# Attention scores in groups of two units, the self mask of S^T in 64-row parts and that of S on VectorE

### What does this kernel compute?

```python
# three attention layers: causal (L0), self (L1 "sa"), cross (L1 "ca")
scores = jnp.einsum('bhqd,bhkd->bhqk', q, k) / jnp.sqrt(D_K)
scores = jnp.where(mask == 0, -1e9, scores)       # self: mask [B,1,S,S]; cross: [B,1,1,S]
attn = jax.nn.softmax(scores, axis=-1)
out = jnp.einsum('bhqk,bhkd->bhqd', attn, v)      # then @ wo, residual, layer norm
...                                               # causal and cross: feed-forward, layer norm
```

### What does the change do?

Units are taken two at a time, one on each row half, for S^T and for S separately: first the group of two S^T units (masks of both, then scores of both, alternating halves), then the group of two S units. In self items the S^T mask becomes two 64-row matmuls for each unit, and the mask of S leaves TensorE: VectorE's reduction of a 128x512 bank becomes two fused instructions, each of 256 columns, that add the mask and take the minimum of the negated sum. The transposes that prepare the S^T mask go from four to sixteen for each self item. The two halves of each PV block come together, and the steps of the chains move. The functions `unit`, `t_unit` and `s_unit` say which tile and heads a unit holds.

```diff
-    "units_t": (0, 32), "units_s": (0, 32),
-    "pv": [(10, 11), (18, 19), (26, 27), (1, 2)],
-    "turn": (21, 4), "o": 6, "heads": 9, "wo": 13, "stats": 14, "z": 20,
-    "x": 0, "up": (5, 8), "down": (12, 14), "t_stats": 15, "t_z": 23,
-    "mask_q": 10, "mask": 17, "in": 20, "qk": 24, "v": 28,
+    "pv": [17, 21, 2, 5], "turn": (22, 6), "o": 10, "heads": 14, "wo": 18, "stats": 20, "z": 24,
+    "x": 1, "up": (9, 13), "down": (19, 21), "t_add": 22, "t_stats": 24, "t_z": 27,
+    "mask_q": 20, "mask": 27, "in": 24, "qk": 27, "v": 30,
...
+def unit(l, u):
+    group, f = divmod(u, 2)
+    if l != CAUSAL:
+        return group % 2, 4 * (2 * (group // 4) + f) + 2 * (group // 2 % 2), 2
+    quad, v = 2 * (group // 3) + f, group % 3
+    return (1, 4 * quad, 4) if v == 0 else (0, 4 * quad + 2 * (v - 1), 2)
 def t_unit(l, u):
 
-    if l != CAUSAL:
-        return u % 2, 2 * (u // 2), 2, 0
-    quad, v = divmod(u, 3)
-    return (1, 4 * quad, 4, P) if v == 0 else (0, 4 * quad + 2 * (v - 1), 2, 0)
+    tile, h0, heads_n = unit(l, u)
+    return tile, h0, heads_n, P if heads_n == 4 else 0
 
 
 def s_unit(l, u):
 
-
-    if l != CAUSAL:
-        return u % 2, 2 * ((u // 2) ^ 2), 2, TOKENS
-    quad, v = divmod(u, 3)
-    quad ^= 1
-    return (0, 4 * quad, 4, P) if v == 0 else (1, 4 * quad + 2 * (v - 1), 2, TOKENS)
-
-
-def units(n, step, between):
-    first, last = between
-    return [u for u in range(n) if step == first + u * (last - first) // n]
+    tile, h0, heads_n = unit(l, u)
+    return (1 - tile if l == CAUSAL else tile), h0, heads_n, P if heads_n == 4 else TOKENS
+def groups(l, step):
+    n = UNITS[l] // 2
+    return [j for j in range(n) if step == j * STEPS // n]
 
 
 class Signals:
...
-        sm_k = ring("sm_k", RING, [P, TILES, TOKENS], bf16)
+        sm_k = ring("sm_k", RING, [P, TILES, 2, TOKENS], bf16)
...
+        masked = ring("masked", 2, [P, 2, TOKENS])
...
-            def pair(tt, ut, ts, us):
...
+            def beside(n, lists):
+                return [mms[n] for mms in lists if n < len(mms)]
+            def t_group(t, j):
+                l, r, n = layer(t), t % RING, S_BASE[t] + 2 * j
+                half_groups = UNITS[l] // 4
+                if j % half_groups == 0:
+                    pe.wait_ge(max_in[r][j // half_groups], 32 * round_of(t))
+                if j == 0 and l == SELF:
+                    pe.wait_ge(*mask_act.upto(t, "copy"))
+                if n >= 2:
+                    pe.wait_ge(p_ready.sem, n)
+                masks, scores = [], []
+                for f in range(2):
+                    kt, h0, heads_n, q0 = t_unit(l, 2 * j + f)
+                    dst, p0, qs = T_BANK[(n + f) % 2], HALF * f, TOKENS - q0
+                    rows = dst[:, :].rearrange("p (h q) -> p h q", h=heads_n)
                     if l == SELF:
+                        masks.append([(rows[:, :, :], half_ident(p0, part),
+                                       sm_k[r][p0:p0 + HALF, kt, part:part + 1, :]
+                                       .broadcast_to([HALF, heads_n, TOKENS])) for part in range(2)])
                     if l == CAUSAL:
+                        masks.append([(rows[:, :, first:last], half_ident(p0, part),
+                                       causal_k[p0:p0 + HALF, part:part + 1, first:last]
+                                       .broadcast_to([HALF, heads_n, last - first]))
+                                      for part, first, last in ((1, 0, P), (0, 0, HALF))])
+                    scores.append([(dst[:, e * qs:(e + 1) * qs],
+                                    stacks[r][p0:p0 + ROWS_T, slot_of(h0 + e), 1, kt * P:(kt + 1) * P],
+                                    stacks[r][p0:p0 + ROWS_T, slot_of(h0 + e), 0, q0:TOKENS],
+                                    e == heads_n - 1) for e in range(heads_n)])
+                for part in range(2):
+                    for dst, lhs, rhs in beside(part, masks):
+                        nc.tensor.matmul(dst, lhs, rhs, start=(part == 0), stop=False, skip_group_check=True)
+                for e in range(4):
+                    for dst, lhs, rhs, last in beside(e, scores):
+                        mm = nc.tensor.matmul(dst, lhs, rhs, start=(l == CROSS), stop=(l == CROSS or last),
+                                              skip_group_check=(l != CROSS))
+                        if last:
+                            mm.then_inc(t_written.sem, 1)
+            def s_group(t, j):
+                l, r, n = layer(t), t % RING, S_BASE[t] + 2 * j
+                if j == 0:
+                    pe.wait_ge(stacked[r], stacked_by(t))
+                if n >= 2:
+                    pe.wait_ge(s_read.sem, n - 1)
+                masks, scores = [], []
+                for f in range(2):
+                    qt, h0, heads_n, keys = s_unit(l, 2 * j + f)
+                    dst, p0 = S_BANK[(n + f) % 3], HALF * f
...
...
-            def pv(t, i, kt):
+            def pv(t, i):
                 l, r = layer(t), t % RING
-                if kt == 0:
-                    if i == 0:
-                        pe.wait_ge(*prep_dve.upto(t, "v"))
-                        if t > 0:
-                            pe.wait_ge(*o_copied.upto(t - 1, "o"))
-                    pe.wait_ge(*p_ready.upto(t, (i + 1) * UNITS[l] // 4 - 1))
-                q0 = P if (kt == 1 and l == CAUSAL) else 0
-                for g in range(4):
-                    mm = nc.tensor.matmul(
-                        O_BANK[32 * g:32 * g + 32, (i // 2) * TOKENS + q0:(i // 2 + 1) * TOKENS],
-                        v_window(r, kt, 4 * i + g), p_sb[:, kt, 4 * i + g, q0:TOKENS],
-                        start=(i == 0 and kt == 0), stop=(i == 3 and kt == 1), skip_group_check=True)
-                if kt == 1:
-                    mm.then_inc(pv_done.sem, 1)
+                if i == 0:
+                    pe.wait_ge(*prep_dve.upto(t, "v"))
+                    if t > 0:
+                        pe.wait_ge(*o_copied.upto(t - 1, "o"))
+                pe.wait_ge(*p_ready.upto(t, (i // 2 + 1) * UNITS[l] // 2 - 1))
+                for kt in range(TILES):
+                    q0 = P if (kt == 1 and l == CAUSAL) else 0
+                    for g in range(4):
+                        mm = nc.tensor.matmul(
+                            O_BANK[32 * g:32 * g + 32, (i // 2) * TOKENS + q0:(i // 2 + 1) * TOKENS],
+                            v_window(r, kt, 4 * i + g), p_sb[:, kt, 4 * i + g, q0:TOKENS],
+                            start=(i == 0 and kt == 0), stop=(i == 3 and kt == 1), skip_group_check=True)
+                mm.then_inc(pv_done.sem, 1)
...
-                bank_free("tail")
+
+                bank_free("out")
                 pe.wait_ge(*mask_dve.upto(t, "bias"))
-                for kt in range(TILES):
+                for part in range(2 * TILES):
                     for qt in range(TILES):
-                        mm = nc.tensor.transpose(
-                            TAIL_BANK[:, :].bitcast(bf16)[:, kt * TOKENS + qt * P:kt * TOKENS + (qt + 1) * P],
-                            sm_q[t % RING][:, qt, kt * P:(kt + 1) * P], ident_b[:])
+                        for p0 in (0, HALF):
+                            mm = nc.tensor.transpose(
+                                OUT_BANK[p0:p0 + HALF, :].bitcast(bf16)
+                                [:, part * TOKENS + qt * P:part * TOKENS + (qt + 1) * P],
+                                sm_q[t % RING][:, qt, part * HALF:(part + 1) * HALF], ident_b[:])
                 mm.then_inc(mask_pe.sem, 1)
-                last_read["tail"] = mask_act.upto(t, "copy")
+                last_read["out"] = mask_act.upto(t, "copy")
 
...
-                    if exists(t - 1) and s in AT["pv"][3]:
-                        pv(t - 1, 3, AT["pv"][3].index(s))
-                    for i in range(3):
-                        if exists(t) and s in AT["pv"][i]:
-                            pv(t, i, AT["pv"][i].index(s))
+                    for j in groups(layer(t), s) if exists(t) else ():
+                        t_group(t, j)
+                    for j in groups(layer(t + 1), s) if exists(t + 1) else ():
+                        s_group(t + 1, j)
+                    for i in range(4):
+                        owner = t if i < 2 else t - 1
+                        if exists(owner) and s == AT["pv"][i]:
+                            pv(owner, i)
...
-                if t > 0 and u * 4 % UNITS[l] == 0:
-                    act.wait_ge(*pv_done.upto(t - 1, u * 4 // UNITS[l]))
+                if t > 0 and u * 2 % UNITS[l] == 0:
+                    act.wait_ge(*pv_done.upto(t - 1, 1 + u * 4 // UNITS[l]))
...
+                if layer(t) == SELF:
+                    n = S_BASE[t] + u
+                    dve.wait_ge(s_read.sem, n - 1)
+                    for e in range(heads_n):
+                        ins = nc.vector.tensor_tensor_reduce(
+                            masked[n % 2][:, e, :], S_BANK[n % 3][:, e * keys:(e + 1) * keys],
```

(52 more changed lines are left out.)

### What did one profiled run look like?

How to read it: one execution, slowest core, us unless ns; L and a number is a source line. 1 busy time by engine, 2 the same in 40 slices (tenths; PEclk the granted TensorE clock), 3 DMA queues, 4 the chain that set the end, 5 groups by cost and what they waited for, 6 DMA issues and landing times.

```text
span 590.0 us, 12566 instructions
## 1 busy us (share of the span) xinstructions
PE 509.4 (86%) x4752; PEld 252.1 (43%) x4752; DVE 358.5 (61%) x784; ACT 297.4 (50%) x617; POOL 256.6 (43%) x518
## 2 busy tenths in 40 slices
PE   3499899999999999999898898997789888888963
PEld 2254455555555443433333333333344444443443
DVE  5765667766774656556555555567567677666231
ACT  2015555555654455455455545556565665666511
POOL 8313537555743435352333423424454464435431
PEclk9999999999999999999999999999899999999775
DMA  7513231332232030312213022022122312300000
GB/s 234 131 38 75 57 65 41 64 56 55 48 55 64 23 56 20 55 29 49 51 21 56 16 43 51 12 53 50 35 36 50 61 31 51 56 11 12 11 3 15
DMA packets 49754, 28.61 MB, mean 48 GB/s; under 512 B 3472, under 2 KB 49312, under 8 KB 49568
## 3 DMA queue, kind: packets, MB, share of 16 engines
q1 hardware_dynamic: 49696, 27.82, 22.9%
HBM read 7.29 MB, written 1.05 MB: 14 GB/s over the span
## 4 chain that ended last, share of the span: by engine, by line
PE 70%; DVE 12%; ACT 10%; issue 3%; POOL 1%; SPq 1%; DMA 1%; POOLq 0%; ACTq 0%; DVEq 0%
PE bank L494 15%; PE bank L465 14%; PE bank L551 5%; PE bank L414 5%; ACT p_sb L657 5%; PE bank L541 5%; PE bank L460 5%; PE bank L585 4%; PE bank L513 4%; DVE neg_max L744 4%; PE bank L441 4%; PE bank L593 3%; PE bank L525 2%; DVE stacks L277 2%; PE bank L506 2%
## 5 line engine op out<-in xcount | busy, mean ns | idle before, releaser
L744 DVE TENSOR_REDUCE neg_max<-bank 128x2 f32<-128x512 f32 (+1 forms) x352 | 238.7, 687 | 175.7 <-PE bank L465 173.3
L657 ACT ACTIVATE p_sb<-bank 128x512 f32<-128x512 f32 x352 | 208.5, 598 | 220.0 <-PE bank L465 218.3
L465 PE MATMUL bank<-stacks 52*128 52x256 bf16 (+3 forms) x1536 | 149.0, 269 | 5.1 <-DVE neg_max L744 3.0
L494 PE MATMUL bank<-p_sb,v_sb 128*32 128x256 f32 (+1 forms) x1536 | 114.0, 381 | 4.7 <-ACT p_sb L657 4.1
L897 POOL CAST max_part<-neg_max 128x16 bf16<-128x16 f32 x48 | 9.5, 198 | 233.7 <-DVE neg_max L744 233.7
L465 PEld LDWEIGHTS bank<-stacks 52*128 52x128 bf16 (+1 forms) x1536 | 57.5, 96 | 97.2 <-issue 66.5
L494 PEld LDWEIGHTS bank<-p_sb,v_sb 128*32 128x32 f32 x1536 | 33.1, 109 | 42.6 <-issue 24.3
L414 PE MATMUL bank<-sm_k,ident_b 128*128 128x512 bf16 x128 | 49.4, 386 | 0.0
L441 PE MATMUL bank<-sm_q,ident_b 128*128 128x512 bf16 x128 | 48.6, 380 | 0.0
L460 PE MATMUL bank<-causal_q,ident_h 64*128 64x256 bf16 (+1 forms) x192 | 40.5, 298 | 9.0 <-DMA stacks<-qk_part 5.6
L541 PE MATMUL bank<-x_t,w_sb 128*128 128x256 f32 x128 | 39.3, 433 | 6.1 <-ACT hid_t L683 5.4
(11 more groups left out here) (93 smaller groups left out, 611.3 us busy)
## 6 DMA issues: line engine op xcount, KB each, us to landing
stacks<-qk_part SPq DMA_DIRECT2D x288, 64.0 KB
sm_int<-self_mask SPq DMA_DIRECT2D x8, 256.0 KB, 2.8
w_sb<-w SPq DMA_DIRECT2D x3, 512.0 KB, 9.6
stacks<-max_rows SPq DMA_DIRECT2D x96, 6.0 KB
row<-bias_row SPq DMA_DIRECT2D x1, 1152.0 KB, 7.4
xs<-x SPq DMA_DIRECT2D x8, 128.0 KB, 2.3
ctx_in<-ctx SPq DMA_DIRECT2D x8, 128.0 KB, 2.7
out<-x SPq DMA_DIRECT2D x8, 128.0 KB, 1.8
```

The costliest lines, as they stand in the source:

```text
L465: mm = nc.tensor.matmul(dst, lhs, rhs, start=(l == CROSS), stop=(l == CROSS or last), skip_group_check=(l == CAUSAL))
L494: mm = nc.tensor.matmul(O_BANK[32 * g:32 * g + 32, (i // 2) * TOKENS + q0:(i // 2 + 1) * TOKENS], v_window(r, kt, 4 * i + g), p_sb[:, kt, ...
L657: nc.scalar.activation(p_sb[:, kt, h0:h0 + heads_n, q0:TOKENS], T_BANK[(S_BASE[t] + u) % 2][:, :].rearrange("p (h q) -> p h q", h=heads_n) ...
L744: nc.vector.tensor_reduce(neg_max[t % 2][:, qt, h0:h0 + heads_n], S_BANK[(S_BASE[t] + u) % 3][:, :].rearrange("p (h k) -> p h k", h=heads_ ...
```

### What were the times without the change?

| | before |
|---|---|
| median of three runs | 593.34 us |
| the profiled execution | 591.77 us, span 590.0 us |
| busy: PE, DVE, ACT, POOL | 509.4, 358.5, 297.4, 256.6 us |
| chain that ended last | PE 70%, DVE 12%, ACT 10%, issue 3% |
| granted clock, mean | 0.972 of full |

### Did it help?

The kernel now needs 7.6% less time.

The changed kernel takes 548.69 us (median of four runs, 548.31 to 549.94) against 596.61 us for the kernel before, run beside it. The ratio is 0.924, interval 0.919 to 0.929. Against the median given ahead of the prediction, 593.34 us, that is 44.7 us less.

The account below looks back on a forecast made before the run. The prediction took TensorE to bound the kernel where the change acts, the self stretch. Its terms: 593 - 29 (mask) - 13 (self turns) - 8 (cross and causal) + 6 (transposes) + 8 (serialization) = 557 us, range 535 to 583.

Parts of the forecast that it names:

- TensorE bounds the self stretch: Self stretch: TensorE limits, busy 36.6 of 40 us at full clock, against VectorE 22.3 and ScalarE 20.2.
- VectorE's fused form costs the old 688 ns: VectorE in self items: two 256-column passes should cost about the old 688 ns and, with slack, not count.
- The mask is worth 128 x 0.23 = 29 us: TensorE in self pairs: taking the second mask away saves 128 times 0.23, about 29 us.
- Turns between full and half rows: TensorE in self pairs: about 0.2 us of turning for each; groups of two halve that, saving 13 us.
- Cross and causal gain 8 us: Cross and causal layers: groups of two halve the turning there too, saving perhaps 8 us.
- Serialization: S^T banks no longer alternate: the next group waits 1.2 us for both exponentials, put at 8 us lost.
- the transposes 6: Preparing the S^T mask: twelve more transposes per self item cost an estimated 6 us in all.
- The way to end slower: All 176 groups wait 1.2 us, half hidden; fused pass takes 1 us a unit: about 608 us; slower 0.07.

### Why was the prediction right, and where its terms were wrong?

The main cause of the measured 8% is that TensorE has less to do in the self slots. The masks and scores of two units of S^T and two of S take 0.97 us instead of 1.72, so 7.8 us a slot instead of 13.8; TensorE's waits hardly changed (1.7 and 1.8 us a slot), and the self slot fell from 23.9 to 18.3 us. Two parts share this. Moving the mask of S to VectorE gives 19.6 us when done alone in the kernel before (592.6 to 573.0 us), and putting it back in the changed kernel costs 22.2 (548.7 to 570.9). The rearrangement as a whole (groups, 64-row masks of S^T, whole PV blocks, new steps) gives the other 22 to 24 us. With 3 or 4 us of uncertainty on each time neither part is shown to be the larger, and how the second divides into groups and new steps was not tested.

The time forecast was 557 us with a range of 535 to 583, and 548.7 was measured. That the sum came so near is in part luck, since errors of opposite sign met. The eleven slots around the self items gained 50 us (259.3 to 209.2), where the forecast's terms for self come to 28 (29 for the mask and 13 for turns, less 6 for transposes and 8 for serialization). The causal and cross slots lost 5 us, where it had them gain 8.

- *TensorE bounds the self stretch, and VectorE's fused form costs the old 688 ns.* Right. A fused instruction of 256 columns lasts 420 ns, but the next starts after 345, so a unit of two takes 0.69 us. VectorE's busy time moved only from 358.5 to 360.9 us in all.
- *The mask is worth 128 x 0.23 = 29 us.* Too much by 7 to 9 us. 0.23 us was the distance from mask to mask; but the second mask also stood ahead of the turn to half rows, which the first one inherits when it goes (0.31 us from the remaining mask to the scores). On TensorE a pair gets 0.22 us shorter. In the kernel before with the mask moved, masks and scores of a self slot fall by 3.3 us, and 0.6 us comes back as waits: the slot falls by 2.7 us (23.9 to 21.2).
- *Turns between full and half rows cost 0.2 us a pair, and groups halve them: 13 us in self.* The price held: one added round trip with 16 columns of work takes 0.21 us, and where the mask of S was put back the two ways alone come to about 0.17 (0.10 and 0.07). The gain of the rearrangement was larger than the turns: 2.9 us of a self slot (21.2 to 18.3, both with the mask moved), where eight round trips are 1.7. With the S^T mask by full-row matmuls the self slot is 18.9 us, so half-row masks give about 0.6; PV in whole blocks takes 3.85 us a slot instead of 4.43. Because TensorE's waits hide part of each, these do not add up exactly, and the share of each in the total stays open.
- *Cross and causal gain 8 us by the same means.* This step failed: six causal slots gained 1.1 us in all, and six cross slots lost 6.5. By the timelines, scores and PV of a causal slot do get 1.3 us shorter (7.6 to 6.3), but TensorE's waits grow from 0.96 to 2.31 us a slot, mostly for the heads that VectorE normalizes and for the projections that ScalarE copies; the slot stays at 20.0 us. In cross the rearranged steps put a normalization that waits 1.15 us for GpSimd ahead of the last row maxima on VectorE; TensorE runs dry, and its granted clock was 0.57 in the next 4 us. The fall of the clock, and not the wait, carries the loss: in the kernel with the mask of S put back, whose cross code is the same, a cross slot with the same waits kept the full clock and took 20.15 us, less than the 20.7 before, while the changed kernel's took 21.7 to 22.6 at mean clocks of 0.78 to 0.92. With that one step moved behind the maxima the kernel took 543.8 us, and the six cross slots 119.9 us instead of 126.6 (122.2 and 123.3 in the two traces of other kernels that keep this step and the cross code). The prediction gave the new steps no price at all.
- *Serialization (a group waits for the exponentials of both S^T banks) costs 8 us, the transposes 6.* TensorE's waits for exponentials ahead of score work grew from 1.5 to 12.0 us, which is near the forecast. The transposes cost 2 us, not 6: sixteen take 0.64 us and four 0.38, in each of eight items.
- *The way to end slower, 1.2 us in every group and a fused pass of 1 us a unit,* did not come about. Other work stands between most groups, and the longest wait of a group for exponentials was 1.2 us. The 608 us put on it is not what its terms make: half of 1.2 us in 176 groups is 106 us, and added to the sum without its 8 us for this (549) that is about 655.

The Trainium skill, in "TensorEngine Tiling (Array Packing)", section Key Properties, says that changing the tiling mode drains TensorE, which changing the tile does not. The traces agree that the change costs time, with the 0.21 us above; that it is a drain they do not show.

### What carries over to other kernels?

Where matmuls on row halves stand among full-row ones, count the changes between the two along the instruction stream, and put work of one kind together; read what a removed matmul is worth from the distance to its successor with and without it, since a neighbour may inherit what it paid. When steps are moved, look on every in-order engine for an instruction that waits for a slower engine ahead of something that TensorE needs. A saving on the busiest engine counts only in the slots that it bounds: here the same rearrangement gave 5.6 us in a self slot with the moved mask, next to nothing in a causal one, and in a cross one 0.3 to 0.6 us at full clock and a loss of 1 to 2 us where the clock fell. So look at the granted clock before a slot's length is put down to the order of its work.

### What did the runs show of the hardware?

- A round trip of TensorE from half-row matmuls to a full-row one of 16 columns and back took 0.21 us, at full clock.
- The granted clock fell without any long pause, and not each time. In the changed kernel TensorE was busy 1.72 of 4 us, with single waits of at most 1.13 us; in the next 4 us its mean clock was 0.57, with 0.50 in the first three of them, and 16 PV matmuls took 1.94 us instead of 1.07. In the kernel with the mask of S put back the same work with the same waits (1.71 of 4 us busy) was followed by a clock of 1.00, and the 16 matmuls took 1.07 us.
- The normalization of 2 x 128 elements a partition is one code line for both chains, yet `z` took a median of 342 ns and `tz` 740 ns for each half in the changed kernel. What ran on GpSimd at the time goes with it. With `tz` moved to later, its two halves took 0.60 us in six slots where nothing of GpSimd ran beside them, and 1.03 to 1.48 us in the nine where GpSimd's elementwise work on 128x256 elements did (in the sixteenth 0.14 us of it ran beside, and it took 0.60). Two of them, and what GpSimd did around them:

```profile
97.67 0.72 POOL L950 TENSOR_TENSOR x_b<-x,row 128x256 f32<-128x256 f32 x1
98.54 0.60 DVE L808 TENSOR_SCALAR tz<-ty,tmean_var,trstd 128x128 f32<-128x128 f32 x2
199.77 0.73 POOL L943 TENSOR_TENSOR x<-zg,row 128x256 f32<-128x256 f32 x1
200.18 1.21 DVE L808 TENSOR_SCALAR tz<-ty,tmean_var,trstd 128x128 f32<-128x128 f32 x2
200.57 0.73 POOL L950 TENSOR_TENSOR x_b<-x,row 128x256 f32<-128x256 f32 x1
```

The Trainium skill, in "SBUF — State Buffer", section Who interferes with whom, says that VectorE's `tensor_scalar` can contend with GpSimd for a shared pair of ports. The pattern fits; which of the two waits for which, and at what, the traces do not show.
